# Cross-attention and mixture-of-experts block: another order of the uses of two PSUM work banks in phase one

**Profiler page.** The page is one execution under the profiler, slowest core; times in us unless marked ns, Lnnn a source line. Parts: engine busy times, 40 slices in busy tenths (PEclk is TensorE's granted clock), DMA queues, the critical chain, the costliest instruction groups (busy, mean ns, idle before and its releaser), DMA issues.

```text
span 1968.8 us, 31175 instructions
## 1 busy us (share of the span) xinstructions
PE 1843.2 (94%) x9682; PEld 1559.5 (79%) x9683; DVE 1226.2 (62%) x3243; ACT 1136.7 (58%) x2438; POOL 483.0 (25%) x350
## 2 busy tenths in 40 slices
PE   6899999997399999999999999999999999999996
PEld 4677777775297889889988988888888888998895
DVE  6578888866366554674476458665656556448643
ACT  3777777774166544674475457665655555448543
POOL 0333555554402020221032011311303031203301
PEclk8999999999599999999999999999999999999998
DMA  6022211212434351444255235544525252426512
GB/s 229 22 86 81 81 54 58 83 62 85 152 129 130 126 145 64 134 159 124 85 165 145 95 89 192 157 117 141 140 110 147 104 144 94 135 81 181 155 63 27
DMA packets 83990, 225.06 MB, mean 114 GB/s; under 512 B 12577, under 2 KB 13217, under 8 KB 83954
## 3 DMA queue, kind: packets, MB, share of 16 engines
q1 hardware_dynamic: 63042, 181.18, 26.2%
q0 software_dynamic: 20912, 43.42, 10.6%
HBM read 184.04 MB, written 40.52 MB: 114 GB/s over the span
## 4 chain that ended last, share of the span: by engine, by line
PE 81%; DVE 9%; issue 4%; ACT 3%; POOL 1%; DMA 1%; DVEq 0%; SPq 0%; POOLq 0%; ACTq 0%
PE banks L909 14%; PE banks L911 14%; PE banks L910 14%; PE banks L1211 10%; PE banks L1212 10%; PE banks L1213 10%; ACT prob L720 2%; PE banks L1165 2%; PE banks L971 1%; PE banks L1197 1%; PE banks L1196 1%; PE banks L983 1%; DVE stats L1347 1%; DVE nmax L1410 1%; POOL slot_table L615 1%
## 5 line engine op out<-in xcount | busy, mean ns | idle before, releaser
L1732 DVE TENSOR_TENSOR h_l<-h_f,h_h 128x768 fp32r<-128x768 f32 (+2 forms) x272 | 247.2, 911 | 548.8 <-ACT h_h L865 548.0
L864 ACT ACTIVATE h_f<-banks,b_cur 128x768 f32<-128x768 f32 (+2 forms) x272 | 235.5, 866 | 458.3 <-PE banks L911 458.0
L909 PE MATMUL banks<-xT_h,w_h 128*128 128x384 f32 (+4 forms) x1344 | 445.0, 331 | 7.7 <-issue 6.3
L911 PE MATMUL banks<-xT_h,w_l 128*128 128x384 f32 (+4 forms) x1344 | 443.5, 330 | 0.0
L910 PE MATMUL banks<-xT_l,w_h 128*128 128x384 f32 (+4 forms) x1344 | 443.0, 330 | 0.0
L684 POOL DMA_INDIRECT out_rows<-y_w,tab_cur x80 | 144.1, 1802 | 979.7 <-DVE y_w L1758 965.1
L1211 PE MATMUL banks<-w_h,h_h 128*128 128x512 f32 x896 | 355.0, 396 | 7.2 <-DVE h_l L1732 6.9
L1212 PE MATMUL banks<-w_l,h_h 128*128 128x512 f32 x896 | 351.3, 392 | 0.0
L1213 PE MATMUL banks<-w_h,h_l 128*128 128x512 f32 x896 | 350.0, 391 | 0.0
L909 PEld LDWEIGHTS banks<-xT_h,w_h 128*128 128x128 f32 x1344 | 254.4, 189 | 34.3 <-DVE xT_l L1723 8.0
L910 PEld LDWEIGHTS banks<-xT_l,w_h 128*128 128x128 f32 x1344 | 254.4, 189 | 16.9
(11 more groups left out here) (199 smaller groups left out, 2607.9 us busy)
## 6 DMA issues: line engine op xcount, KB each, us to landing
raw_w<-in_w SPq DMA_DIRECT2D x258, 512.0 KB, 4.1
out_rows<-x SPq DMA_DIRECT2D x33, 256.0 KB, 2.5
x_sb<-in_x SPq DMA_DIRECT2D x8, 1024.0 KB, 6.3
xr<-in_x SPq DMA_DIRECT2D x8, 1024.0 KB, 8.1
xn_rows<-xn SPq DMA_DIRECT2D x28, 256.0 KB, 2.1
b_sb<-in_b SPq DMA_DIRECT2D x16, 256.0 KB, 10.6
xg<-xn_rows,tab_next POOLq DMA_INDIRECT x85, 3.9
xn_rows<-x SPq DMA_DIRECT2D x5, 256.0 KB
```

The lines of the kernel that those rows point to most:

```text
L864: act.activation(h_f[:, u % 2, cols], h_filling(u)[:, cols], ACT.Gelu, bias=bias)
L909: pe.matmul(dst, ah, bh, start=(i == 0), stop=False)
L911: ins = pe.matmul(dst, al, bh, start=False, stop=(i == n - 1))
L1732: return dve.tensor_tensor(h_l[:, u % 2, cols], h_f[:, u % 2, cols], f32(h_h[:, u % 2, cols]), ALU.subtract)
```

**Starting point.**

| | before |
|---|---|
| median of three runs | 1968.96 us (1968.8 to 1970.51) |
| the profiled execution's own time | 1970.61 us |
| its span | 1968.8 us |
| TensorE matmul busy | 1843.2 us, 94% of the span |
| VectorE busy | 1226.2 us, 62% |
| ScalarE busy | 1136.7 us, 58% |
| granted TensorE clock, mean | 0.975 |
| chain of waits, TensorE's share | 81% |

**Reference program.**

```python
def reference(x, ctx, g_xattn, g_ffn, ...):
    x = x + tanh(g_xattn[0]) * attention(layernorm(x), ctx, ctx, w_q, ..., b_o)
    x = x + tanh(g_ffn[0]) * ffn(layernorm(x), router_w, router_b, w1, b1, w2, b2)
    return x

def attention(query, key, value, ...):        # 16 heads of 32
    q, k, v = proj(query, w_q, b_q), proj(key, w_k, b_k), proj(value, w_v, b_v)
    attn = softmax(einsum('bhqd,bhkd->bhqk', q, k) / sqrt(32), axis=-1)
    out = einsum('bhqk,bhkd->bhqd', attn, v)
    return out.transpose(0, 2, 1, 3).reshape(B, -1, 512) @ w_o.T + b_o

def ffn(x, ...):
    logits = x2d @ router_w.T + router_b
    vals, idx = top_k(logits, 2)
    pos = cumsum(one_hot(idx)) - 1            # place in the expert's list, capacity 640
    ...                                       # each expert: gelu(rows @ w1 + b1) @ w2 + b2
    return weighted sum of the two experts' rows
```

**Modification.** Each of the four row turns x2T comes one step later; x2T 1 thereby moves from the last step of a pass to the first of the next, so that 1, 2 and 3 now belong to the group two back. The router's products lt and lg stand next to each other in step 3, xT 0 moves from step 3 to 4 and the counts rt from step 4 to 6. The spot where one bank comes twice in a row moves from pv 3 and lt to lt and lg. VectorE's side work is laid out anew, ScalarE takes pv 3 in step 1, ahead of the second half of the exponentials, and the end of phase one gets the row turn that now lags further.

```diff
--- before.py
+++ after.py
@@ -73,28 +73,28 @@
 
 
 SLOTS = [
-    ([("q", 2, 0)], [("x2T", 2, 2)], [("pv", 1, 1)]),
-    ([("q", 3, 0)], [("x2T", 3, 2)], [("pv", 2, 1)]),
-    ([("pv", 3, 1)], [], [("lt", 0, 2)]),
-    ([("O", 0, 1)], [("lg", 0, 2)], [("xT", 0, -1)]),
-    ([("O", 1, 1)], [("xT", 1, -1)], [("rt", 0, 2)]),
+    ([("q", 2, 0)], [("x2T", 1, 2)], [("pv", 1, 1)]),
+    ([("q", 3, 0)], [("x2T", 2, 2)], [("pv", 2, 1)]),
+    ([("pv", 3, 1), ("x2T", 3, 2)], [], []),
+    ([("O", 0, 1)], [("lt", 0, 2)], [("lg", 0, 2)]),
+    ([("O", 1, 1)], [("xT", 0, -1)], [("xT", 1, -1)]),
     ([("O", 2, 1)], [("xT", 2, -1)], [("xT", 3, -1)]),
-    ([("O", 3, 1)], [("x2T", 0, 1)], [("pv", 0, 0)]),
-    ([("q", 0, -1)], [("x2T", 1, 1)], [("q", 1, -1)]),
+    ([("O", 3, 1)], [("rt", 0, 2)], [("pv", 0, 0)]),
+    ([("q", 0, -1)], [("x2T", 0, 1)], [("q", 1, -1)]),
 ]
 
 
 SIDE = [
-    (["x stats 0"], ["x stats 1"], ["x stats 2", "x stats 3"]),
-    (["x mean"], ["x seed", "x root 0"], ["x root 1", "x root 2", "x norm 0"]),
-    ([], ["x norm 1"], []),
-    (["p stats 0"], ["c 0"], ["x norm 2", "c 1", "v"]),
-    (["p stats 1", "c 2"], ["x norm 3", "p mean"], ["p seed", "t 0"]),
-    (["r stats 2", "p root 0"], ["p root 1", "p root 2"], ["p norm 0", "p norm 1"]),
-    (["r stats 3"], ["r mean", "r seed"], ["t 1"]),
-    (["r root 0", "t 2"], ["r root 1", "r root 2", "t 3", "r norm 2", "r norm 3"], ["t 4"]),
+    (["x stats 0"], ["x stats 1"], ["s norm 3", "x stats 2", "x stats 3"]),
+    (["x mean"], ["x seed", "x root 0"], ["x root 1"]),
+    (["x root 2", "x norm 0"], ["x norm 1"], []),
+    (["p stats 0"], [], ["c 0", "v"]),
+    (["p stats 1"], ["p mean", "c 1", "x norm 2"], ["p seed"]),
+    (["r stats 2", "p root 0", "c 2"], ["p root 1", "p root 2", "x norm 3"], ["p norm 0", "p norm 1"]),
+    (["r stats 3"], ["r mean", "r seed", "t 0"], ["t 1"]),
+    (["r root 0", "t 2"], ["r root 1", "r root 2", "t 3"], ["r norm 2", "t 4"]),
 ]
-SIDE_LAG = {"x": -1, "p": 1, "r": 1, "c": 2, "t": 2, "v": 0}
+SIDE_LAG = {"x": -1, "p": 1, "r": 1, "s": 2, "c": 2, "t": 2, "v": 0}
 
 SIDE_LINKS = {"stats": 1, "mean": 1, "seed": 3, "root": 3, "norm": 0, "v": 0,
               "c": (1, 1, 2), "t": (5, 2, 1, 5, 4)}
@@ -117,8 +117,8 @@
 
 
 CYCLE = [u[:2] for slot in SLOTS for place in slot for u in place]
-FIRST_HALF = CYCLE.index(("lt", 0))
-RING_BANK = {u: (i + (i >= FIRST_HALF)) % 2 for i, u in enumerate(CYCLE)}
+BLOCKS_TO_LOGITS = CYCLE.index(("lg", 0))
+RING_BANK = {u: (i + (i >= BLOCKS_TO_LOGITS)) % 2 for i, u in enumerate(CYCLE)}
 RING_BANK.update({("v", b): b for b in range(BATCH)})
 PER_CYCLE = [sum(RING_BANK[u] == b for u in CYCLE) for b in range(RING)]
 
@@ -426,7 +426,7 @@
             eng.wait_ge(work_drained[w.bank(*use)], w.count(*use))
 
         PV_BANK = {1: 5, 2: 6, 3: 7}
-        X2T_BANK = {(G - 2, 2): 4, (G - 2, 3): 5, (G - 1, 0): 4, (G - 1, 1): 5, (G - 1, 2): 6, (G - 1, 3): 7}
+        X2T_BANK = {(G - 2, 1): 4, (G - 2, 2): 5, (G - 2, 3): 4, (G - 1, 0): 4, (G - 1, 1): 5, (G - 1, 2): 6, (G - 1, 3): 7}
         X2T_COUNT = {use: i + 1 for i, use in enumerate(X2T_BANK)}
         BLOCK_BANK = {G - 2: 4, G - 1: 0}
         LOGIT_BANK = {G - 2: 5, G - 1: 1}
@@ -756,7 +756,7 @@
                 for j in range(NHALF):
                     first, amid, after = SLOTS[j]
                     for kind, i, lag in first:
-                        if w.has(lag):
+                        if w.has(lag) and (kind, i) != ("pv", DC - 1):
                             use(w, g, kind, i)
                     if j < 2 and w.has(1):
                         take_pT(g - 1, NHALF - 2 + j)
@@ -773,6 +773,8 @@
                     for kind, i, lag in after:
                         if kind == "q" and w.has(lag):
                             use(w, g, kind, i)
+                    if j == 1 and w.has(1):
+                        use(w, g, "pv", DC - 1)
                     if w.has(0):
                         exps(g, j, 1)
                     if j == 2 and isinstance(g, int) and g == 0:
@@ -821,6 +823,7 @@
 
             end_context(1)
             take_pT(G - 1, NHALF - 2)
+            end_rows(G - 2, 1)
             end_rows(G - 2, 2)
             end_rows(G - 2, 3)
             end_blocks(G - 2)
@@ -1129,8 +1132,10 @@
                 pe.wait_ge(work_drained[b], done)
             end_context(1)
             turn_probs(G - 1, NHALF - 2)
+            end_rows(G - 2, 1)
+            pe.wait_ge(end_context_drained, 1)
             end_rows(G - 2, 2)
-            pe.wait_ge(end_context_drained, 1)
+            pe.wait_ge(end_rows_drained, 1)
             end_rows(G - 2, 3)
             end_output(0, 0)
             end_output(1, 0)
@@ -1668,6 +1673,9 @@
                                          op0=ALU.mult, op1=ALU.add).then_inc(end_output_drained, 1)
 
             end_context(1)
+            dve.wait_ge(end_rows_filled, 1)
+            dve.wait_ge(xn2_stored[1], (G - 2) * (16 * TPG // 2) + 16)
+            normalise(xn2[:, 1, :], x2[:, 0, :], 3, pair_mv).then_inc(xn2_ready, 1)
             reciprocals(G - 1, NHALF - 1)
             end_logits(G - 2)
             end_context(2)
```

**After the run.** The edit cost 2.6% of the run time.

| | before | after |
|---|---|---|
| median | 1968.97 us (6 runs, 1968.8 to 1970.51) | 2020.68 us (6 runs, 2015.62 to 2027.4) |
| ratio to before, 95% interval | | 1.0261 (1.0245 to 1.0276) |
| the profiled execution's own time, its span | 1970.61, 1968.8 us | 2015.62, 2013.8 us |
| TensorE matmul busy | 1843.2 us, 94% | 1851.2 us, 92% |
| granted TensorE clock, mean | 0.975 | 0.970 |

The change costs 51.7 us by the medians, where 0.8 us less than before was forecast. The profiled execution is the fastest of the six, so the traces stand 45.0 us apart.

What follows compares the result with a forecast made beforehand. TensorE was taken to set the pace where the change acts. Six groups of -0.1, minus 0.7, plus 0.5 made about -0.8 us, so 1968.2 us, with 1963.5 to 1973.5 in 8 cases of 10.

Steps and rivals of the forecast that it cites:

- a group is the same within 0.3 us: Full group of phase one, 54.2 us: TensorE waits lost and gained nearly cancel, leaving its length unchanged within 0.3 us.
- One more normalisation: End of phase one: one more row turn and normalisation there, costing at most 1 us.
- 2.03 us is traded for 2.2: Per group: waits of 1.51 (router product) and 0.52 (probability turn) vanish; row turn 3 waits some 2.2 for block 2's split.
- the forecast's way to the faster side: Context block 2's split about 1 us earlier: six groups then give 1963 us; faster by over 0.2% had chance 0.24.
- The last output product may wait 0.3 longer: Last output product of a group: 0.3 us more waiting, as one-hot work stands ahead of x turn 2's split.
- The wait of 0.3 before context block 1 goes: Before context block 1: 0.3 us wait goes, as one row normalisation leaves the place ahead of query block 1's split.
- The way to the slower side: One-hot work and step 4's doubled x turns delay VectorE, 0.8 us a group, 1974 us; slower by over 0.2%: 0.21.
- 0.7 less in group 1: Group 1, which has no router product: an earlier split of context block 3 may save 0.7 us.
- at most 1 us more at the end: End of phase one: an added row turn and normalisation cost at most 1 us, entered in the sum as 0.5.

**Why the prediction was wrong.**

The main cause of the 51.7 us is where the change put two row normalisations in VectorE's list, and neither was priced. With both put elsewhere the kernel took 1979.15 us in place of 2020.68, so 41.5 of the 51.7 us were back. The rest lay in VectorE's list as well: with context block 2 also split before the seed of the x statistics it took 1966.79 us, against 1970.87 for the kernel before (ratio 0.9977), with the new order of the bank uses untouched.

**The sum "a group is the same within 0.3 us" failed, by leaving out a consumer.** The forecast checked the uses that wait for a bank, and not those that wait for a row. The third place of step 5 turns x row 3 straight behind the scores. Its normalisation, made in step 4 before, came to stand behind step 5's row maximum, which itself needs those scores, and two root rounds. In the trace the row maximum began at 246.70, late behind other small work, and the normalisation ended at 249.79. The turn waited 4.75 to 4.80 us in a full group, 30.6 us over seven groups, and ran on at half clock: the output product behind it took 3.8 instead of 2.9 us. Putting this one normalisation back in step 4 gave 1988.53 us, 32.2 us of the loss; it would have been more, had not 1.7 us of waiting come up before the next output product.

**"One more normalisation" was counted at its usual length.** The forecast priced a normalisation of the second layernorm only at the end of phase one, at most 1 us. In the groups it said that one leaves its old place, and not what it costs where it arrives. In step 0 it stood beside GpSimd's bias addition of 4.60 us and took 4.62 us instead of 0.54. The split of query block 3 stood behind it, and a context block waited 2.3 us in four groups and 1.6 us in one; in two of the four the clock fell to half behind that wait. Moving it ahead of the addition gave 2009.05 us, 11.6 us less. With the addition cut to 8 of 512 columns it took 0.54 us where it stood. The trace of the kernel before held the warning, and the forecast read it only as a fixed delay: the seed of the x statistics took 1.16 us for four columns, beside GpSimd's scaling of the probabilities, which ended at 316.14 us, the seed at 316.17:

```profile
314.25 1.89 POOL L621 TENSOR_TENSOR prob<-prob,rinv 128x1024 f32<-128x1024 f32 x1
```

The Trainium skill, "SBUF — State Buffer", section "SBUF: two separate sides", tells why: VectorE and GpSimd share one port pair as an exclusive lock, held for a whole instruction by a VectorE operation in a two-port mode or by GpSimd, and the other one blocks. The traces agree: the normalisation (one SBUF tensor in and one out) began at 212.78 us, behind the addition's start at 212.51, and took 4.62 against 0.54 us, while the splits of context blocks, which read PSUM, took 0.67 to 0.69 us also where they began inside a GpSimd operation.

**"2.03 us is traded for 2.2" was right.** Row turn 3 waits for context block 2's split: 2.15 to 2.20 us in three groups of the changed kernel (0.7 to 0.9 where the blocks ahead ran at half clock), 2.4 with both normalisations moved; the router product and the probability turn behind it wait no more. The cause was right as well: with the split ahead of the seed and a root round the wait fell to 0.58 us. That is also the forecast's way to the faster side, a split of block 2 about 1 us earlier; it gave 4.1 us against the kernel before where 6 were forecast. What the sum lacked was the clock: a wait of 2.4 us in one piece was followed in some groups by a stretch at half clock that made the group 1.6 us longer (56.9 to 57.0 against 55.4 us), which the smaller waits of the kernel before, 1.51 us at the most in its full groups, did not do in its trace.

**"The last output product may wait 0.3 longer" was mis-sized.** The sum did not even hold the 0.3: 2.2 for 2.03, 0.3 gone and 0.3 come make +0.2 us a group, and -0.1 was written. The slip is 1.6 us over six groups, too little to matter here. The direction and the cause (one-hot work ahead of the split of x turn 2) were right; it waits 1.73 us once the larger stalls are gone, against 0.25, so 1.5 longer. Moving the one-hot work behind the row maximum took 0.94 us of that away and brought 1979.15 to 1973.79 us. VectorE runs without a break from step 4 into step 5, so all that was added ahead of the split counts in full, and not only the one-hot work. What makes up the remaining 0.5 us was not isolated; the doubled x splits of step 4 and the normalisation of x row 2, which the change moved into step 4, are the candidates.

**The wait of 0.3 before context block 1 goes**: right, no such wait is left with both normalisations moved. **The way to the slower side** named VectorE's load in steps 4 and 5 and priced it at 0.8 us a group, 1974 us. The engine was right, and step 5 was where the dearer of the two normalisations stood, but the work named (one-hot rows and doubled x turns) was not what cost most, and the price was a tenth: a group grew by 8 us.

**"0.7 less in group 1" and "at most 1 us more at the end"**: the first output product of group 1 did wait less, 0.35 in place of 1.44 us, but x row 3's turn waited 3.5 and 3.3 us in the two groups ahead of the full ones. The end of phase one got shorter and not longer.

The account closes: by the two traces the five groups between the first and the last router product of the loop took 308.0 us in place of 270.1 (+37.9), the start of the loop +10.1, and the end of phase one up to phase two's first gather (at 526.96 us before, 572.00 after) 96.4 in place of 99.3 (-2.9), together 45.0 us, the whole difference of the spans. Of the 32.8 us by which the four full groups grew, 24.2 are waits, and most of the other 8.5 the half clock behind the waits of 4.8 and, in two groups, of 2.3 us.

**What to carry to other kernels.**

When work moves in the in-order list of an engine, list every reader of every moved result, not only the uses of the resource that the change is about, and ask of each what now stands ahead of it: a result placed behind an instruction that itself waits for TensorE costs the whole chain up to it. Ask next what the neighbour engine runs at that moment: here a VectorE normalisation of 0.54 us, placed beside a GpSimd addition of 4.60 us, lasted as long as the addition. And several waits of TensorE are not worth their sum: joined into one piece of 2.3 us or more they cost the clock as well in some of the groups here.

**What the runs showed of the hardware.**

- The same normalisation of 128 x 512 floats took 0.54 us alone and 4.62 us beside a GpSimd addition of 4.60 us, though reading statistics (0.68 us) or splitting a bank (0.68 us) beside GpSimd's work went at their usual pace. The first instruction of the seed, four columns, took 1.32 us beside a GpSimd scaling and 0.16 us without.
- The clock fell to 0.50 each time that TensorE had stood for 4.8 us, and in some groups after 2.3 to 2.5 us. A wait of about 2.4 us before row turn 3 brought it in all four full groups with only the second layernorm's normalisation moved, in three of four with both moved, and in one of four with the one-hot work moved too, so such a wait is no sure price. With no wait over 1.8 us in the groups the clock stayed at 1.00 through all four.
- The changed kernel's times spread over 11.8 us (2015.62 to 2027.4) where six of the kernel before spread over 1.7; nineteen later ones of the kernel before spread over 7.1 (1968.59 to 1975.65). Its profiled execution, the fastest, had a mean clock of 0.970, and its slowest had 0.962.
